# Extra bf16 products of zeros on TensorE in the expert stage's batches and in the prologue's groups

### What does this kernel compute?

```python
x = x + L0_attn(_layernorm(x))          # its prologue: layernorm, transposes, dt projection
x = x + L0_xattn(_layernorm(x), ctx)
x = x + L0_ffn(_layernorm(x))           # the expert stage, below
x = x + L1_attn(_layernorm(x))
x = x + L1_xattn(_layernorm(x), ctx)
x = x + L1_ffn(_layernorm(x))
...
def _L0_ffn_ref(x, controller, f1, bias, f2):
    grouped = x.reshape(B, g, t, d)
    logits = jnp.einsum('bgtd,des->bgtes', grouped, controller) + tie
    perm = (logits == jnp.max(logits, axis=-3, keepdims=True))
    dispatched = jnp.einsum('bgtd,bgtes->bgesd', grouped, perm)
    inner = jax.nn.relu(jnp.einsum('bgesd,desf->bgesf', dispatched, f1) + bias)
    intermediate = jnp.einsum('bgesf,esfd->bgesd', inner, f2)
    out = jnp.einsum('bgesd,bgtes->bgtd', intermediate, perm)
```

### What was edited?

The two phases get a tile of bf16 zeros that GpSimd fills at the start of each. Before each batch's up TensorE issues three products of 128 x 512 zeros, before each down two, and before the dt products of each prologue group two. They write the bank that the products after them write anyway, and those overwrite it. They stand after the waits of the work that they precede.

```diff
@@ ssd_phase (prologue)
+        warm, s_warm = m.sb("warm", [P, 4 * P], BF16), m.sem("warm")
...
+            pool.memset(warm[:, :], 0.0).then_inc(s_warm, 1)
...
+            pe.wait_ge(s_warm, 1)
...
                 if k == FIRST["dtm"]:
                     pe.wait_ge(s_xnT, g + 1)
                     need(pe, s_rdt, g - WAYS + 1)
+                    for _ in range(2):
+                        pe.matmul(flat(pb[h][1][:, :, :]), warm[:, 0:P], warm[:, :], start=True, stop=True)
                     for j in range(GROUP):
@@ expert_choice_phase
+        warm, s_warm = m.sb("warm", [P, SG * P], BF16), m.sem("warm")
...
+            pool.memset(warm[:, :], 0.0).then_inc(s_warm, 1)
...
             pe.wait_ge(G.s_expert, 48)
+            pe.wait_ge(s_warm, 1)
+
+            def keep_warm(b, times):
+
+                for _ in range(times):
+                    pe.matmul(flat(bank[:, b, :, :]), warm[:, 0:P], warm[:, :], start=True, stop=True)
...
                 elif c:
                     pe.wait_ge(s_resT, c * CS)
+                keep_warm(b % 2, 3)
                 for e in range(BATCH):
...
                 pe.wait_ge(s_relu, n + 1)
                 if b:
                     pe.wait_ge(s_result, n)
+                keep_warm(4, 2)
                 for e in range(BATCH):
```

### Where does the old version spend its time?

The page is one execution under the profiler, slowest core; times in us unless marked ns, Lnnn a source line. Parts: engine busy times, 40 slices in busy tenths (PEclk is TensorE's granted clock), DMA queues, the critical chain, the costliest instruction groups (busy, mean ns, idle before and its releaser), DMA issues. The chain is left out here.

```text
span 1482.2 us, 29729 instructions
## 1 busy us (share of the span) xinstructions
PE 1237.6 (84%) x10839; PEld 961.4 (65%) x10843; DVE 1151.9 (78%) x3266; ACT 868.4 (59%) x1786; POOL 620.2 (42%) x870
## 2 busy tenths in 40 slices
PE   5789999999995999997557777786699999995544
PEld 4658787878774677775346656574588888873223
DVE  4479999999993899997353545434699999994998
ACT  4545665656652555552133443443899999973765
POOL 3225555455552555553000202022488888871015
PEclk9979999999998999997556777777799999996865
DMA  6000000000001000000500000000000000000003
GB/s 150 1 1 2 2 2 2 2 2 2 2 1 39 22 23 19 23 16 10 179 1 1 2 1 2 2 3 15 4 15 16 15 15 16 19 9 0 1 22 92
DMA packets 36465, 27.74 MB, mean 19 GB/s; under 512 B 3900, under 2 KB 35554, under 8 KB 36322
## 3 DMA queue, kind: packets, MB, share of 16 engines
q1 hardware_dynamic: 34032, 23.35, 5.5%
q10 hardware_dynamic: 2290, 2.50, 0.5%
HBM read 21.64 MB, written 4.19 MB: 17 GB/s over the span
## 5 line engine op out<-in xcount | busy, mean ns | idle before, releaser
L1027 POOL TENSOR_TENSOR g_var_eps<-g_mv,g_eps 128x8 f32<-128x8 f32 x8 | 1.6, 203 | 291.2 <-DVE g_mv L1278 291.2
L474 PEld LDWEIGHTS a_p<-a_xdt,a_mix 64*64 64x64 f32 x2048 | 62.6, 135 | 26.0 <-issue 26.0
L605 DVE SCALAR_TENSOR_TENSOR a_cv<-a_pad,a_convh,a_th 128x256 f32<-128x256 f32 x128 | 75.4, 612 | 3.5 <-ACT a_th L357 2.6
L1554 PE MATMUL d_p<-d_hc,e_gate_up 128*128 128x256 f32 x256 | 68.9, 393 | 0.3
L448 PE MATMUL a_p<-a_mix,a_after 128*128 128x512 f32 x128 | 68.4, 617 | 0.8 <-ACT a_mix L363 0.8
L1563 PE MATMUL d_p<-e_down,d_mm 128*128 128x128 f32 x512 | 67.7, 275 | 0.9 <-DVE d_mm L1654 0.9
L474 PE MATMUL a_p<-a_xdt,a_mix 64*64 64x28 f32 x2048 | 66.0, 217 | 1.5 <-POOL a_xdt L271 1.4
L1563 PEld LDWEIGHTS d_p<-e_down,d_mm 128*128 128x128 f32 x512 | 64.7, 192 | 2.9 <-DVE d_mm L1654 1.3
L1547 PE MATMUL d_p<-d_hc,e_gate_up 128*128 128x256 f32 x256 | 66.0, 380 | 0.0
L624 DVE TENSOR_TENSOR a_mix<-a_mix,a_gm 128x512 f32<-128x512 f32 x64 | 64.6, 1051 | 1.1
L1060 ACT ACTIVATE c_result<-c_p 128x1024 f32<-128x1024 f32 x32 | 31.0, 1021 | 57.1 <-PE c_p L1159 57.1
(11 more groups left out here) (292 smaller groups left out, 4224.7 us busy)
## 6 DMA issues: line engine op xcount, KB each, us to landing
g_X<-in_x SPq DMA_DIRECT2D x8, 512.0 KB, 8.7
b_ctxT<-in_ctxT SPq DMA_DIRECT2D x32, 128.0 KB, 2.0
c_f<-in_f SPq DMA_DIRECT2D x4, 1024.0 KB, 12.5
d_ctxT<-in_ctxT SPq DMA_DIRECT2D x32, 128.0 KB, 2.0
out_x<-g_X SPq DMA_DIRECT2D x16, 256.0 KB, 2.3
a_w_in<-in_w_in ACTq DMA_DIRECT2D x1, 516.0 KB
c_result<-in_wvT ACTq DMA_DIRECT2D x1, 512.0 KB, 5.4
c_result<-in_wout ACTq DMA_DIRECT2D x1, 512.0 KB, 7.6
```

Of the source, the lines that this page charges most:

```text
L474: ins = pe.matmul(flat(lo[:, :, :])[rows, at:at + HP], mix[rows, h, j, q, :], xdt[rows, h, j, HP * q:HP * q + HP], start=True, stop=True)
L605: dve.scalar_tensor_tensor(dst[:, h, c, :].rearrange("p (b s) -> p b s", b=BPT), pad[:, h, c, :, q:q + SEQ], convh[:, c, q:q + 1], src[:, ...
L1554: ins = pe.matmul(flat(half(hi, c)), gu[:, FC + 2 * n + c, :], hc[:, h, 1, :], start=True, stop=True)
```

### How long did it take before?

| what | value |
|---|---|
| the profiled execution's own time | 1484.15 us |
| its span | 1482.2 us |
| mean granted TensorE clock | 0.877 |
| TensorE products busy | 1237.6 us, 84% |
| VectorE busy | 1151.9 us, 78% |
| ScalarE busy | 868.4 us, 59% |
| f32 product of 512 columns (L448), mean of one | 617 ns |
| granted clock, 10 to 70 us (prologue) | 1.00 |
| granted clock, 704 to 741 and 741 to 778 us (expert stage) | 0.52, 0.57 |
| granted clock, 852 to 855 and 855 to 858 us (batches) | 0.98, 1.00 |

### What happened to the run time?

Slower: a run takes 1.6% more time than it did.

The kernel after the change takes 1504.62 us, the median of four executions (1499.89 to 1509.28), against 1480.54 us for the kernel before: +24.1 us, ratio 1.0164, 95% interval [1.0142, 1.0185].

What follows compares the result with a forecast made beforehand. It took TensorE to sit inside closed loops of waits in the prologue and expert stage. Prologue +6 us, experts about 22 us spent and 18 us back: about +10 us, 1492 us, range 1465 to 1508.

Steps and rivals of the forecast that it cites:

- the mechanism: Prologue and expert stage: zero products lengthen closed loops of waits, and a higher TensorE clock gives part of the time back.
- its three outcomes: Whole kernel: faster by over 1% (chance 0.22), within 1% (0.42), slower by over 1% (0.36).
- Prologue: the term: Prologue: 32 zero products add 16 x 0.43 us, less some hidden weight load, for +6 us.
- The step: Prologue: granted clock already 1.00 from 10 to 70 us, so 16 x 0.43 us less hidden weight load, +6 us.
- The hidden weight load: Prologue: some weight load is hidden, taking an unstated part off 16 x 0.43 us to leave +6 us.
- extra activity there can only cost: Prologue: with the clock already at 1.00, extra products can only lengthen the loop of 3.50 us a group.
- Experts, spent: Expert stage: 80 zero products cost +17 us at full clock, about +25 us with mixed levels; about 22 us taken.
- that case: Expert stage: the 80 zero products cost about +25 us with the mixture of clock levels of the kernel before.
- Experts, given back: Expert stage: higher clock returns a third to a half of 47 us, 18 us, through ups, downs, routing and last turn.
- The reason given for the limit: Expert stage: the clock falls between down and next up; zero products stand either side, so only 18 of 47 us return.
- The strongest rival: Expert stage: full clock through all batches returns 47 us for 17 + 6 spent, 1458 us; faster by over 1%: 0.22.

### Why was the prediction right and wrong?

The prediction was slower by about 10 us, 1492 us; measured were 1504.62 us, +24 us. The sign was right, and so was the mechanism, columns on the path paid for in part by clock; the sum was less than half of what came. Two of its terms were too small, the time of the prologue's zero products by 5 us and that of the experts' by 8 us. All of the first and half of the second come from the clock's level at the places where they run. The likeliest of its three outcomes, within 1%, was not the one that came.

**The main cause, outright.** The zero products stand behind the waits of two closed loops, so their columns are added to the path, and the clock that they buy pays only part of it. The prologue's 32 cost 10.75 us and give nothing back that the traces show; the experts' 80 add 30.3 us in the trace and leave the expert stage 13.1 us longer, from a mean of 278.9 us in four traces without them to 292.0 us in five with them. Together that is 24 us. That it is the columns in these places was shown in two ways: with 8 columns instead of 512 in the same places the kernel took 1.0014 of the time before [0.9988, 1.0040], and with the experts' 80 products moved behind down, where TensorE waits for ScalarE, and none in the prologue, it was faster than before, 0.9936 [0.9907, 0.9965].

**Prologue: the term was mis-sized, +6 us against 10.75 us, since it was priced at the wrong level.** The step read the granted clock as 1.00 from 10 to 70 us and took two products of 0.21 us, 0.43 us a group, less some weight load hidden behind them. But that trace has no record of the clock before 70.5 us, and the profile counts such time as full speed. The products show the lower level: a pair of zero products takes 1.04 us here, as a pair in the expert stage does at a recorded clock of 0.50 (1.06 us), and not 0.59 us as at 1.00. So the first of the prologue's small dt products starts 46.83 - 46.00 = 0.83 us after the wait ends, in place of at once. The hidden weight load was forecast rightly: from the first dt product to the transposes it is 1.57 us instead of 1.72 us, 0.15 us less. That makes the 0.68 us a group. The Trainium skill, "TensorE: Matmul & The Clock Gate", in "Step-by-step: what each phase is for", says that TensorE pulls weight loads ahead of products in flight. The trace agrees: the first f32 load of the dt products began at 46.41 us, while the zero products ran until 47.04 us. With the same zero products moved behind the transposes, into the wait for ScalarE's copy, the group stayed at 3.51 us and the kernel took 0.9970 of the time before.

**Prologue: that extra activity there can only cost came true, but not for its reason.** The reason was that the clock is at full there already. It was at the lower level, so there was something to gain, and the forecast was lucky in that the zero products did not gain it: in all sixteen pairs the second product started 0.40 us after the first, and f32 products of 256 columns took 0.63 us each, as at the lower level, right up to the first record of the clock at 90.4 us. The stretch behind the prologue was 3.8 us shorter in the trace after the change, but also 3.5 us shorter in a kernel with no zero products in the prologue (35.6 against 39.1 us), and only 1.7 us shorter with those of the prologue alone (37.4 us). So it is no effect of them.

**Experts, spent: about 22 us were put into the sum, 30.3 us were added.** The start-to-start delays in the trace are 1.42 us for three zero products at the low level and 0.75 us at the high one, 0.99 us and 0.52 us for two. The third product alone is 0.43 us and 0.23 us, close to the 0.43 and 0.21 us that the prediction took. The Trainium skill, same page, "Wait — 56ns, not 53.3ns?", gives 427 and 216 ns from start to start for 512 columns at the two clocks, and the trace agrees. Two things made the term too small, with about 4 us each. One is a start-up time of about 0.12 us at each of the 32 places, which the sum did not have. The other is the level: ten of the sixteen triples and seven of the pairs ran wholly or mostly at 1.2 GHz. The triples stand right behind the gap in which the clock falls. The prediction named that case, +25 us with the mixture of levels of the kernel before, and then discounted it.

**Experts, given back: 18 us forecast, 17 us by the means.** 30.3 - 13.1 = 17 us come back; against the one trace of before alone it would be 21 us. The forecast named the down products and the up products as the places. Four downs took 3.69 us where nine did before, and all sixteen downs together took 38.9 us against 48.3 us. Ten ups were slow after, twelve before; the forecast had counted ten slow ups and eight slow downs to start from, somewhat too few. That so close a number came is in part luck, since the traces without zero products themselves differ by 7 us. The reason given for the limit was right. The clock falls in the wait between down and the next up, and zero products on either side of it do not prevent that: in the second and third chunk's batches the granted clock was 0.71 and 0.71 before and 0.72 and 0.70 after. Part of the low time was merely moved onto the zero products.

**The strongest rival, the clock held at full through all batches and 1458 us, fell.** The stage's clock went from 0.72 to 0.78, but ten of the sixteen ups still took 1.5 to 1.94 us rather than 1.10 us. Most of the stage's rise lies in the first chunk's batches (0.61 to 0.74) and in the last chunk's (0.60 to 0.90), and the last chunk, which has no routing gaps, was already fast in two kernels with no zero products in the stage (19.0 us for its batches, against 24.6 us before and 22.3 us after).

**What is not settled.** Timed alone, the prologue's part cost 1.0036 and the experts' part 1.0048, the whole 1.0164 and 1.0167. A delay of 10.1 us made by ScalarE in place of the prologue's zero products cost 1.0090 alone and 1.0142 with the experts' zero products, which nearly adds up, and the stages in the traces add up too. The low figure is that of the prologue's part alone. Its trace had the shortest expert stage of all, 275.2 us, with no zero products in it. Of the 7.2 us by which it is shorter than before, 5.6 us lie in the last chunk's batches; why was not found. Nor is it excluded that activity in the prologue gives a few microseconds back later, since the zero products in the wait there gave 0.9970. Part of the gap may also be the chip: both parts were timed beside the kernel before at 1486.10 us, the whole beside it at 1480.54 and 1482.10 us.

### What carries over to other kernels?

Work that is to keep TensorE's clock up must stand where TensorE already waits, not behind the wait: here the same 80 products gave 1.0048 of the time before when they stood in front of up and down, and 0.9936 behind down. Read from the timeline which wait ends last and how long it is, and put no more columns there than fit. Behind down they did not quite fit: the path grew by 0.5 us there.

Price such work at the level at which it will run. Check a granted clock of 1.00 against the duration of a product of known size, since time without a clock record is shown as 1.00 too: here a pair of 512-column products took 1.04 us under such a 1.00 and 0.59 us under a recorded one.

A higher mean granted clock is no proof of gain: it rose from 0.877 to 0.897 between two traces of which the second is 15.7 us longer.

### What did the runs show of the hardware?

In all eleven traces TensorE ran at its lower level through the whole prologue and up to the first clock record, 70.5 to 90.4 us into the kernel: each 256-column f32 product just ahead of the record took 0.63 us. In the traces where such products follow at once they took 0.38 us behind it. In the prologue TensorE was busy for 48 of 60 us, and two more products of 512 columns a group did not bring the level up.

The first f32 weight load behind the two zero products began while the second of these still ran, and this took 0.15 us off the 0.83 us that they occupied: the loop became 0.68 us longer. With no zero products in it, the length of one and the same expert stage varies by 7 us between traces of four kernels (275.2 to 282.4 us) with the granted clock (0.76 to 0.72) and with no change in that stage's instructions. This is as large as the effect of many changes, and one trace on each side is then not enough to split a difference into causes.
